# A two-layer transformer on one core: how the query and key parts of the first attention are copied

### What is the reference?

```python
def _L0_attn_ref(x, Wq, bq, Wk, bk, Wv, bv, Wo, bo):       # NH = 16 heads, HD = 16
    q = (x @ Wq.T + bq).reshape(B, S, NH, HD).transpose(0, 2, 1, 3)
    k = (x @ Wk.T + bk).reshape(B, S, NH, HD).transpose(0, 2, 1, 3)
    v = (x @ Wv.T + bv).reshape(B, S, NH, HD).transpose(0, 2, 1, 3)
    scores = jnp.einsum('bhqd,bhkd->bhqk', q, k) / np.sqrt(HD).astype(jnp.float32)
    probs = jax.nn.softmax(scores, axis=-1)
    ctx = jnp.einsum('bhqk,bhkd->bhqd', probs, v)
    ctx = ctx.transpose(0, 2, 1, 3).reshape(B, S, NH * HD)
    return ctx @ Wo.T + bo
...
x = x + _L0_attn_ref(_layernorm(x, axis=-1), ...)   # softmax attention, 16 heads
x = x + _L0_ffn_ref(_layernorm(x, axis=-1), ...)    # 8 experts, the best 2 of each token, and a shared one
x = x + _L1_attn_ref(_layernorm(x, axis=-1), ...)   # linear attention with decay, blocks of 64
x = x + _L1_ffn_ref(_layernorm(x, axis=-1), ...)    # 8 experts, the best one of each token
```

### What was edited?

- The columns of Wq and Wk are reordered, so that for the first eight heads the first four lie in the first 64 partitions of a projection and the next four in the last 64. The pairs of the first eight heads (projections 0 and 1, 4 and 5) are copied in two passes of 12 DMAs of half the size, four heads each; TensorE waits for the pass that holds its heads. The pairs of the last eight heads are copied as before.
- The parts of batch 1 get a buffer of their own in R4, so batch 1 no longer waits for the copies of batch 0. The one piece of expert weights that would overwrite it first waits for batch 1's copies.
- The negative maxima of a unit go with one DMA, not three.
- GpSimd adds the output bias to X ahead of its constants, not behind the third parts of batch 1.
- In a quarter, ScalarE takes exponentials and negative maxima before the parts, and VectorE the negative maxima before the remainder.

```diff
...
         bv_row = part(R2, 7424, H)
         bo_row = part(R2, 7680, H)
-        PC = part(R3, 0, 4, 3 * S, dt=BF16)
+        PC = [part((R3, R4)[b], (0, 11008)[b], 4, 3 * S, dt=BF16) for b in range(B)]
         RES = part(R3, 3072, 2, S)
...
         part2_done = sem("part2_done")
         part3_done = sem("part3_done")
-        parts_moved = sems("parts_moved", 8)
+        parts_moved = [sems(f"parts_moved{i}_", 2) for i in range(8)]
         bias_added = sem("bias_added")
...
             eng.wait_ge(drained[bank], n + 1)
+        def wait_moved(eng, i):
+            for hg in range(1 if proj_key(i)[2] else 2):
+                eng.wait_ge(parts_moved[i][hg], 96)
+
         def tok(t, n=1):
...
             groups = (((0, 1, 2), (3, 4), (5,)), ((0, 3, 5), (1, 4), (2,)))
-            def move_part(i, k):
+            def move_part(i, k, hg):
                 qk, b, m = proj_key(i)
+                heads = HP if m else HP // 2
+                first = HP * m + heads * hg
                 sp.wait_ge((part1_done, part2_done, part3_done)[k], i + 1)
                 for g in groups[qk][k]:
-                    sp.dma_start((QP, KP)[qk][b][HD * g:HD * g + HD, HP * m:HP * m + HP, :],
-                                 PC[:, i % 4, S * k:S * k + S]).then_inc(parts_moved[i], 16)
-
-            def move_pair(i):
+                    sp.dma_start((QP, KP)[qk][b][HD * g:HD * g + HD, first:first + heads, :],
+                                 PC[b][HD * heads * hg:HD * heads * hg + HD * heads, i % 4, S * k:S * k + S])\
+                        .then_inc(parts_moved[i][hg], 16)
+
+            def move_pair(i, hg=0):
                 for j, k in ((i, 0), (i + 1, 0), (i, 1), (i, 2), (i + 1, 1), (i + 1, 2)):
-                    move_part(j, k)
-
-            move_pair(0)
+                    move_part(j, k, hg)
+
+            move_pair(0, 0)
+            move_pair(0, 1)
             move_pair(2)
...
             def ffn0_weights(c):
                 cols = slice(704 * c, 704 * c + 704)
+                if cols.stop > 11008 >= cols.start:
+                    for i in range(4, 8):
+                        wait_moved(sp, i)
                 sp.dma_start(R4[:, cols], d["ffn0"][:, cols]).then_inc(in_ffn0, 16)
...
                     wait_drained(sp, ("nm", u))
                     b, g = divmod(u, 4)
-                    for a in range(3):
-                        sp.dma_start(QP[b][KR + a:KR + a + 1, 4 * g:4 * g + 4, :]
-                                     .rearrange("a h (q t) -> a (h q) t", t=P),
-                                     NMT[16 * a:16 * a + 16, u % 2, :]).then_inc(negmax_loaded[u], 16)
-                    if u < 2:
-                        move_pair(4 + 2 * u)
+                    sp.dma_start(QP[b][KR:KR + 3, 4 * g:4 * g + 4, :].rearrange("a h (q t) -> a (h q) t", t=P),
+                                 NMT[:, u % 2, :]).then_inc(negmax_loaded[u], 16)
+                    if u == 0:
+                        move_pair(4, 0)
+                        move_pair(4, 1)
+                    if u == 1:
+                        move_pair(6)
...
             def third_part(i):
                 pool.wait_ge(part2_done, i + 1)
-                if i >= 4:
-                    pool.wait_ge(parts_moved[i - 4], 96)
-                g.tensor_tensor(PC[:, i % 4, 2 * S:3 * S], RES[:, i % 2, :], PC[:, i % 4, S:2 * S],
+                pc = PC[i // 4][:, i % 4, :]
+                g.tensor_tensor(pc[:, 2 * S:3 * S], RES[:, i % 2, :], pc[:, S:2 * S],
                                 ALU.subtract).then_inc(part3_done, 1)
...
                     .then_inc(consts, 1)
                 pool.wait_ge(consts, 6 + b)
+
+            pool.wait_ge(in_rows0, 32)
+            for b in range(B):
+                pool.wait_ge(xn_done, TB * (b + 1))
+                xs = X[:, TB * b:TB * b + TB, :]
+                g.tensor_tensor(xs, xs, bo_row.unsqueeze(1).to_broadcast([P, TB, H]), ALU.add)\
+                    .then_inc(bias_added, 1)
...
                 third_part(i)
-            pool.wait_ge(in_rows0, 32)
-            for b in range(B):
-                pool.wait_ge(xn_done, TB * (b + 1))
-                xs = X[:, TB * b:TB * b + TB, :]
-                g.tensor_tensor(xs, xs, bo_row.unsqueeze(1).to_broadcast([P, TB, H]), ALU.add)\
-                    .then_inc(bias_added, 1)
-
-            pool.wait_ge(parts_moved[7], 96)
+            for i in range(4):
+                wait_moved(pool, i)
             g.memset(HS[0:P // 2, MS - 1, :], 0.0).then_inc(hidden_zero, 1)
...
                     act.wait_ge(in_bias, 16)
                 bank = wait_filled(act, ("qk", i))
-                if i >= 4:
-                    act.wait_ge(parts_moved[i - 4], 96)
-                s.activation(PC[:, i % 4, 0:S], ps[:, bank, :], ACT.Identity, bias=bias_col[:, qk, m:m + 1])\
+                s.activation(PC[b][:, i % 4, 0:S], ps[:, bank, :], ACT.Identity, bias=bias_col[:, qk, m:m + 1])\
                     .then_inc(part1_done, 1)
...
             def second_part(i):
                 wait_drained(act, ("qk", i))
-                s.activation(PC[:, i % 4, S:2 * S], RES[:, i % 2, :], ACT.Copy).then_inc(part2_done, 1)
+                s.activation(PC[i // 4][:, i % 4, S:2 * S], RES[:, i % 2, :], ACT.Copy).then_inc(part2_done, 1)
...
             for q in range(NQ):
                 w = quarter_of(q)
-                if "split" in w:
-                    second_part(w["split"])
-                if "project" in w:
-                    first_part(w["project"])
                 if "score" in w:
...
                     bank = wait_filled(act, ("nm", u))
                     if u >= 2:
-                        act.wait_ge(negmax_loaded[u - 2], 48)
+                        act.wait_ge(negmax_loaded[u - 2], 16)
                     s.activation(NMT[:, u % 2, :], ps[0:48, bank, 0:P // 2].bitcast(BF16), ACT.Copy)\
                         .then_inc(drained[bank], 1)
+                if "split" in w:
+                    second_part(w["split"])
+                if "project" in w:
+                    first_part(w["project"])
                 if "pv" in w and w["pv"][1] == 3:
...
                 bank, _ = uses.at["qk", i]
                 v.scalar_tensor_tensor(RES[:, i % 2, :], ps[:, bank, :], bias_col[:, qk, m:m + 1],
-                                       PC[:, i % 4, 0:S], ALU.add, ALU.subtract).then_inc(drained[bank], 1)
+                                       PC[b][:, i % 4, 0:S], ALU.add, ALU.subtract).then_inc(drained[bank], 1)
...
                 if "v" in w:
                     take_v(*w["v"])
-                if "split" in w:
-                    remainder(w["split"])
                 if "max" in w and qt == 3:
...
                     link(v.tensor_copy(nm[:, 16:32], nres[:]))
                     v.tensor_tensor(nm[:, 32:48], nres[:], nm[:, 16:32], ALU.subtract).then_inc(negmax_done, 1)
+                if "split" in w:
+                    remainder(w["split"])
                 if "norm" in w:
...
                     u, qt = w["max"]
                     b, g = divmod(u, 4)
-                    if qt == 0 and g % 2 == 0:
-                        for i in (4 * b + g, 4 * b + g + 1):
-                            pe.wait_ge(parts_moved[i], 96)
+                    if qt == 0 and g < 3:
+                        m, hg = divmod(g, 2)
+                        for i in (4 * b + 2 * m, 4 * b + 2 * m + 1):
+                            pe.wait_ge(parts_moved[i][hg], 96)
                     if "score" in w:
...
                         pe.wait_ge(consts, 7)
                     if kt == 0:
-                        pe.wait_ge(negmax_loaded[u], 48)
+                        pe.wait_ge(negmax_loaded[u], 16)
                     for h in range(4):
...
-    by_dim = np.arange(256).reshape(2, 8, 16).transpose(0, 2, 1).reshape(256)
+    dims = np.arange(256).reshape(16, 16)
+    by_dim = np.concatenate([dims[:4].T.ravel(), dims[4:8].T.ravel(), dims[8:].T.ravel()])
     wq, wk, wv, wo = (a["L0_attn_" + n].T for n in ("Wq", "Wk", "Wv", "Wo"))
...
```

### What does the profiler show before the change?

The page is one execution under the profiler, slowest core; times in us unless marked ns, Lnnn a source line. Parts: engine busy times, 40 slices in busy tenths (PEclk is TensorE's granted clock), DMA queues, the critical chain, the costliest instruction groups (busy, mean ns, idle before and its releaser), DMA issues.

```text
span 483.0 us, 6782 instructions
## 1 busy us (share of the span) xinstructions
PE 435.9 (90%) x2287; PEld 252.0 (52%) x2287; DVE 245.3 (51%) x552; ACT 170.2 (35%) x351; POOL 91.7 (19%) x102
## 2 busy tenths in 40 slices
PE   6677599899899899799999998989989899999994
PEld 4442222233422374276777756565857656666663
DVE  5358978688494245413222207785685613333332
ACT  3502456577478832102343382323003021111110
POOL 2751500000000000750000037530000421111112
PEclk9979979899999998799999999999999999999998
DMA  6992989665370000535997123180000163221000
GB/s 198 118 117 27 111 98 246 231 224 174 134 263 3 2 0 1 174 112 164 325 322 264 56 88 99 44 355 4 1 1 1 73 229 97 68 58 43 12 17 0
DMA packets 33408, 55.01 MB, mean 114 GB/s; under 512 B 5469, under 2 KB 22111, under 8 KB 33248
## 3 DMA queue, kind: packets, MB, share of 16 engines
q1 hardware_dynamic: 30480, 47.23, 36.7%
q0 software_dynamic: 2896, 7.36, 4.5%
HBM read 32.55 MB, written 16.54 MB: 102 GB/s over the span
## 4 chain that ended last, share of the span: by engine, by line
PE 74%; DVE 13%; issue 4%; DMA 4%; ACT 3%; SPq 1%; POOLq 0%; POOL 0%; DVEq 0%; ACTq 0%
PE ps L1364 49%; PE ps L1478 5%; DVE MX L1023 5%; PE ps L1459 4%; PE ps L1425 4%; PE ps L1580 2%; DMA R<-NMT 2%; PE ps L1550 2%; PE ps L1674 2%; DMA R<-R 1%; PE ps L1697 1%; PE ps L1350 1%; SPq L504 1%; PE ps L1486 1%; PE ps L1693 1%
## 5 line engine op out<-in xcount | busy, mean ns | idle before, releaser
L1364 PE MATMUL ps<-R 128*128 (+1 forms) x520 | 155.9, 444 | 2.2 <-DVE R L1229 1.8
L1364 PEld LDWEIGHTS ps<-R 128*128 128x128 f32 x520 | 94.0, 190 | 37.9 <-issue 26.4
L1023 DVE TENSOR_REDUCE MX<-ps 128x1 f32<-128x512 f32 x128 | 79.9, 683 | 21.8 <-PE ps L1425 21.8
L790 ACT ACTIVATE R<-ps 128x512 f32<-128x512 f32 x128 | 67.3, 604 | 33.1 <-PE ps L1459 32.9
L1182 DVE TENSOR_TENSOR R<-ps,R 128x176 f32<-128x176 f32 (+1 forms) x38 | 18.2, 480 | 90.0 <-PE ps L1364 49.7
L1425 PE MATMUL ps<-R 96*128 96x512 bf16 x128 | 49.8, 403 | 14.0 <-issue 7.1
L681 POOL DMA_INDIRECT sorted_x<-rows_all,slot x24 | 24.1, 1002 | 178.1 <-DVE slot L1145 171.4
L1459 PE MATMUL ps<-R 99*128 99x512 bf16 x128 | 47.2, 394 | 3.6 <-DMA R<-NMT 2.9
L1364 PE MATMUL ps<-XT,R 128*128 128x512 f32 x88 | 43.6, 652 | 3.2 <-DVE R L1229 3.2
L860 ACT ACTIVATE R<-ps 128x176 f32<-128x176 f32 (+1 forms) x38 | 16.3, 428 | 65.2 <-PE ps L1364 65.2
L1425 PEld LDWEIGHTS ps<-R 96*128 96x128 bf16 x128 | 12.7, 100 | 50.2 <-issue 24.9
(11 more groups left out here) (195 smaller groups left out, 471.9 us busy)
## 6 DMA issues: line engine op xcount, KB each, us to landing
R<-in_ffn SPq DMA_DIRECT2D x16, 512.0 KB, 5.0
R<-in_ffn SPq DMA_DIRECT2D x20, 352.0 KB, 5.3
R<-R SPq DMA_DIRECT2D x48, 128.0 KB, 6.9
sorted_x<-blank SPq DMA_DIRECT2D x8, 514.0 KB, 4.0
R<-in_gate SPq DMA_DIRECT2D x1, 4096.0 KB, 14.9
R<-sorted_x SPq DMA_DIRECT2D x15, 257.0 KB, 2.9
sorted_x<-blank SPq DMA_DIRECT2D x12, 256.0 KB, 2.5
R<-sorted_x SPq DMA_DIRECT2D x23, 128.0 KB, 3.5
```

Of the source, the lines that this page charges most:

```text
L790: s.activation(PT[:, i % NPT, :], ps[:, bank, :], ACT.Exp, scale=1.0 / HD ** 0.5)\
L1023: v.reduce_max(MX[:, u, h, qt:qt + 1], ps[:, bank, :], AX.X).then_inc(drained[bank], 1)
L1364: ins = t_.matmul(out, lhsT, rhs, start=n == 0, stop=n == len(pairs) - 1, **kw)
```

### How fast was the old version?

| | before |
|---|---|
| time, median of 3 runs | 486.91 us (485.61 to 487.85) |
| the profiled execution: its own time, and the span of its page | 484.76 us, 483.0 us |
| busy share of the span: PE, DVE, ACT, POOL | 90%, 51%, 35%, 19% |
| chain that ended last, by engine | PE 74%, DVE 13%, issue 4%, DMA 4%, ACT 3% |
| the first 27.5 us: PE busy, granted clock, DMA share | 16.70 us, 0.96, 0.86 |
| 27.5 to 61 us: PE busy, DVE busy, granted clock | 25.43 us, 29.10 us, 0.91 |
| 61 to 94 us: PE busy, DVE busy, granted clock | 29.87 us, 23.59 us, 0.87 |
| 94 to 165 us: PE busy, DVE busy, granted clock | 67.48 us, 46.49 us, 1.00 |

### What was predicted before the run?

TensorE was taken to wait for copies and VectorE; 10 us gained up to quarter 11, cut by the stall on unit 2's negative maxima and the lower clock to about 8.5 us: 478.5 us expected, between 474 and 483.

### Faster or slower?

Faster: a run takes 2.5% less time than it did.

The changed kernel took 473.1 us (median, 471.99 to 476.57) against 487.38 us of the kernel before on the same chip: ratio 0.975, 95% interval 0.9708 to 0.9792. On a second chip the ratio was 0.978 (0.9706 to 0.9862; 472.57 against 483.1 us). Ratios are of fast runs alone, while two medians hold one run in a slower state each: 483.1 us before, and 481.87 us for whole copies with the bias addition back (480.4 without that run).

A forecast was written before the change was run, and what follows sets the result against it.

The forecast's parts named there:

- The halves let the maxima start about 5.5 us earlier: Kernel start: first 12 copies carry half as much, issuing sets the pace, they land at about 22 us instead of 27.50.
- The negative-maximum steps of VectorE lose some 3.4 us once GpSimd's bias addition is elsewhere: VectorE's two steps of 1.65 and 2.11 us beside GpSimd's 4.30 us addition: some 3.4 us go; elsewhere about 0.2 us.
- Taking the negative maxima first saves perhaps 1.5 us; the single DMA has no term: Order in a quarter: negative maxima first saves perhaps 1.5 us more, making 10 us up to quarter 11.
- Unit 0's maxima leave at about 40 us, and 24 issues of some 15 us then let unit 1's leave at about 55: SyncE queue: unit 0's maxima leave at about 40 us (46.91 before), then 24 copies are issued, not 12.
- The last copies start at 55.5 us, unit 2's maxima arrive at about 77: SyncE queue: last copies start at about 55.5 instead of 64.29 us; same queue delivers unit 2's maxima 9 us earlier.
- TensorE then stalls some 6 us, and this caps the gain: Before unit 2's scores: TensorE ready at about 71 us, maxima at about 77; not all 10 us reach the end.
- The doubled issues of batch 1 hold unit 1's and unit 2's maxima back: Strongest way to the other side: held-back maxima, stalls and the low clock eat the whole gain, 488 us.
- The lower clock behind the longer stall costs about 1 us: After the stall before unit 2's scores: TensorE stays at the lower clock for a while, costing about 1 us.

The follow-up runs named there:

- run 121: Not a run number: 121 is GB/s, in the run with batch 1's first pair copied whole (12 DMAs) against the changed kernel; 474.37 us against 472.57.

### Why was the prediction right in its direction and too small in its size?

The kernel became faster by 2.2 to 2.5% (ratios 0.978 and 0.975), and the forecast was faster, by 8.4 us of 486.9. The median, 473.1 us, lies 0.9 us under the forecast's range of 474 to 483. **The main cause of the gain: the scores of the third unit of heads (unit 2) get their negative maxima 10.4 us earlier, because the stream of copies ahead of these maxima in the SyncE queue no longer stands still while SyncE waits.** The scores began 86.47 us into the trace before and at 76.10 us in a trace of the changed kernel whose first copy left at the same 11.78 us. On the second chip the medians lie as far apart (483.1 and 472.57 us). Behind these scores nothing was gained for certain: 396.5 us to the end before, 396.9 and 393.1 us in two traces of the changed kernel.

The pauses show in the DMA engines. The trace of before, from 40 to 49 us (length, then busy us and instructions of PE, PEld, DVE, ACT and POOL, the granted clock, the DMA share, GB/s), and the SyncE queue there:

```profile
40.00:49.00 9.00, 6.22 (x19) 2.25 (x18) 7.20 (x16) 2.57 (x5) 2.30 (x2) 1.00 0.01 2
```
```profile
46.91 1.84 SPq L540 DMA_DIRECT2D R<-NMT  x3
48.79 7.74 SPq L504 DMA_DIRECT2D R<-R  x12
```

Batch 0's copies had landed, and SyncE issued batch 1's only behind unit 0's maxima, at 48.79 us. A second, shorter pause stood in front of the last copies (38 GB/s from 62 to 66 us), where SyncE waited for unit 1's maxima. With whole copies and the rest of the change the engines still stood from 40 to 46 us, but no more at unit 1's maxima. With halves neither pause was there: unit 0's maxima left at 36.98 us, ahead of the last landing of batch 0.

Where the 10.4 us come from, by undoing parts, one trace each, counted from the first copy to unit 2's scores: 74.7 us before; 71.4 with only the order in a quarter, the single DMA and batch 1's own buffer; 68.9 with the bias addition moved as well; 64.3 with halves, the whole change. So 3.3, 2.5 and 4.5 us. The split depends on the order of undoing: with halves but the bias addition at its old place it was 64.0 us, so there the halves bring 7.4 us, and the move then adds nothing. In the medians of one chip the halves are worth 5.4 us (478.02 to 472.57). What the order, the single DMA and the buffer are worth each was not tested.

Point by point:

- *The halves let the maxima start about 5.5 us earlier.* Right: 5.9 us (27.50 to 21.58 us). The halves were paced by their issues; the first 13 landed 2.6 us after their issue (median).
- *The negative-maximum steps of VectorE lose some 3.4 us once GpSimd's bias addition is elsewhere.* Right for the steps: 1.65 and 2.11 us became 0.17 each, and the maxima that VectorE took from PSUM beside the moved addition ran in 0.60 us each, as elsewhere. Wrong as a term of the sum: with the bias addition alone put back the kernel took 472.67 us, against 472.57. TensorE waited 3.5 us more at quarter 8 and 4.2 us less in front of unit 2's scores. SyncE, and with it the queue of copies, was not held up: it was still issuing batch 1's halves when unit 1's maxima were ready. With whole copies, where SyncE waited for these maxima, the move brought unit 2's scores 2.5 us forward (71.4 to 68.9 us from the first copy); in the times this difference stays within the intervals. The Trainium skill (SBUF — State Buffer, "SBUF: two separate sides") says that VectorE and GpSimd share a pair of ports as an exclusive lock: a GpSimd instruction, or a VectorE instruction of certain kinds (with two inputs from SBUF, for one), holds it to its end, and the other blocks. The traces agree: the second of the two steps has two such inputs, and with the addition back the steps ended at 49.01 and 51.14 us, as the two GpSimd instructions of the addition did (48.98 and 51.10). In all three kernels that have the addition there the two steps took 1.5 to 2.1 us each, and under 0.2 us in those that moved it.
- *Taking the negative maxima first saves perhaps 1.5 us; the single DMA has no term.* Too small: with these two and batch 1's own buffer as the only changes unit 2's scores began 3.3 us earlier, counted from the first copy. There unit 0's maxima left 2.4 us earlier, and SyncE needed 0.86 us for them instead of 1.84.
- *Unit 0's maxima leave at about 40 us, and 24 issues of some 15 us then let unit 1's leave at about 55.* The 55 came out (54.22 us), by luck in part. Unit 0's maxima left at 36.98 us, 9.9 us earlier than before and not 7: this is the term that was too small. The halves alone bring 8.0 us of it (33.2 to 25.2 us behind the first copy), more than the 5.8 us by which the first maxima start earlier; in the stretch between, from 28 to 40 us, the granted clock was 0.83 with whole copies and 1.00 with halves. From unit 0's maxima to unit 1's it took 17.2 us and not 15, as the 24 issues took 15.9 us and the maxima's own DMA and a gap came on top. The two misses nearly cancel.
- *The last copies start at 55.5 us, unit 2's maxima arrive at about 77.* Right: 55.03 and 76.05 us with the first copy at 11.78 us.
- *TensorE then stalls some 6 us, and this caps the gain.* Right: 7.0 us. With the weight pieces started three quarters later (and three for each quarter instead of two), so that none stood ahead of unit 2's maxima, the stall was 1.44 us and the kernel took 465.33 us, 7.2 us less.
- *The doubled issues of batch 1 hold unit 1's and unit 2's maxima back.* True of unit 1's: they were ready at 48.9 us and left at 54.22, when the issues were done, and TensorE waited 1.2 us for them. For unit 2's this step failed. With batch 1's first pair in 12 whole copies SyncE was done 6 us before unit 1's maxima were ready, and yet unit 2's scores began 1.3 us later (65.6 against 64.3 us from the first copy), and the kernel took 474.37 us. What holds unit 2's maxima is the stream of copies itself, in that run 121 GB/s with no pause from 33 to 71 us, and the weights behind it. That run had one more DMA of 256 KB at the start, and most of its 1.3 us arose ahead of batch 1; so the doubled issues cost unit 2's maxima little or nothing.
- *The lower clock behind the longer stall costs about 1 us.* Unit 2's scores reached their third quarter 7.75 us after their start before (86.47 to 94.22), 8.03 us in the first trace of the changed kernel (77.94 to 85.97) and 8.87 us in the second (76.10 to 84.97). So the longer stall cost 0.3 and 1.1 us; the granted clock behind it was 0.50 in all three traces.

On the first chip the medians lie 14.3 us apart (487.38 and 473.1), 3.9 us more than the 10.4 us. Traces show one thing that may make this up: in one stretch of the first expert layer the same 108 matmuls took 36.1 us at a granted clock of 0.77 in one execution of the changed kernel and 31.6 us at 1.00 in another, and the kernel before was seen only at 0.77. How often each kernel gets which is open.

### What carries over to other kernels?

Where one queue carries a stream of copies and small messages that others wait for, look for the moments when the DMA engines stand still: a gain early on counts as far as it closes such a pause. What stands ahead of the message in the queue costs its transfer time: six weight pieces of 352 KB, about 5.6 us by estimate at the 387 GB/s measured here, and unit 2's scores began 5.3 us earlier when none stood there. A wait that lies ahead of a longer one on the same engine can be worth nothing, unless what sets the longer one is held up by it too: with GpSimd's bias addition put back TensorE waited 3.5 us more, and 4.2 us less at the later wait. Copying first what is needed first, in smaller pieces, was worth 5 us although it doubled the number of issues.

### What did the runs show of the hardware?

Copies from SBUF to SBUF that write 16 partitions ran at about 120 GB/s whenever they queued: 116 to 129 GB/s over stretches of 9 us and more at a DMA share of 1.10 to 1.16, while weight loads that write 128 partitions ran at 387 GB/s at a share of 1.04. Copies of 64 KB that were issued every 0.64 us ran at 100 GB/s with a share of 0.30. So at nearly the same rate the share was almost four times as high once a queue had formed, and it says little of what is left. The Trainium skill (SBUF — State Buffer, "Door 1: The DMA port swizzle") has partitions 0 to 15 reach four of sixteen DMA ports, measured there at 104 GB/s. The traces here agree in kind, with a rate that is somewhat higher; each copy here writes one of six groups of 16 partitions, and it is the measured rate that the stream of copies follows.
